# One 256-column product per node tile for P and Q, its scaling split by tiles between ACT and DVE, and Q's bias carried by rows of the edge product

### What is the reference?

```python
h  = relu(layernorm(x))                              # 6250 x 256
xf = layernorm(h @ ntm_w.T + ntm_b, norm_g, norm_b)  # 6250 x 128
edge_attr = rbf @ rtm_w.T + rtm_b                    # 106250 x 128
cat = concatenate((xf[src], xf[dst], edge_attr))
e   = layernorm(cat @ l1_w.T + l1_b, ln_g, ln_b)
m   = gelu(e) @ l2_w.T + l2_b
agg = segment_sum(m, dst)
out = x + agg @ mtn_w.T
```

### What was edited?

The four tiles of a chunk had eight products of 128 columns, all P of a chunk in one PSUM bank and all Q in another. Now each tile has one product of 256 columns, with P and Q side by side, two tiles in a bank. ACT scales the first two tiles (P and Q), DVE the other two, without a bias; ACT alone scales the last chunk's one tile. The bias of Q, divided by 16, stands in rows 80 to 95 of `win_q`, and those rows of `edge_t` are one. Each engine waits for the stores of both tables, and each store waits for both engines.

```diff
-        pq_ps = pre_ps[:, :, :].rearrange("p s (k t f) -> p s k t f", k=2, t=CT)
+        pq_ps = pre_ps[:, :, :].rearrange("p s (t f) -> p s t f", t=CT)
...
                     for t in range(tiles):
-                        for part in range(2):
-                            nc.tensor.matmul(pq_ps[0:rows, slot, part, t, :], yc_s[:, slot, t * P:t * P + rows],
-                                             ab_t[:, part * FEAT:(part + 1) * FEAT], start=True, stop=True)
+                        nc.tensor.matmul(pq_ps[0:rows, slot, t, :], yc_s[:, slot, t * P:t * P + rows], ab_t[:, :],
+                                         start=True, stop=True)
...
-                    act.wait_ge(p_out[1 - slot], slot_loaded(c, 1 - slot))
-                    for t in range(tiles):
-                        ins = nc.scalar.activation(pq_s[0:rows, 1 - slot, t, 0:FEAT],
-                                                   pq_ps[0:rows, 1 - slot, 0, t, :], ACT.Copy,
+                    for out_of in (p_out, q_out):
+                        act.wait_ge(out_of[1 - slot], slot_loaded(c, 1 - slot))
+                    for t in range(min(tiles, CT // 2)):
+                        ins = nc.scalar.activation(pq_s[0:rows, 1 - slot, t, :], pq_ps[0:rows, 1 - slot, t, :], ACT.Copy,
                                                    scale=rs[0:rows, 1 - slot, 4, CT + t:CT + t + 1])
-                    ins.then_inc(p_scaled, 1)
+                    ins.then_inc(low_scaled, 1)
...
-                    dve.wait_ge(q_out[1 - slot], slot_loaded(c, 1 - slot))
-                    for t in range(tiles):
-                        ins = nc.vector.scalar_tensor_tensor(
-                            pq_s[0:rows, 1 - slot, t, FEAT:2 * FEAT], pq_ps[0:rows, 1 - slot, 1, t, :],
-                            rs[0:rows, 1 - slot, 4, CT + t:CT + t + 1], q_bias[0:rows, :], ALU.mult, ALU.add)
-                    ins.then_inc(q_scaled, 1)
+                    for out_of in (p_out, q_out):
+                        dve.wait_ge(out_of[1 - slot], slot_loaded(c, 1 - slot))
+                    if tiles == CT:
+                        for t in range(CT // 2, CT):
+                            ins = nc.vector.tensor_scalar(
+                                pq_s[0:rows, 1 - slot, t, :], pq_ps[0:rows, 1 - slot, t, :],
+                                rs[0:rows, 1 - slot, 4, CT + t:CT + t + 1], None, ALU.mult)
+                        ins.then_inc(high_scaled, 1)
...
-                        sp.wait_ge(scaled, c + 3)
+                        sp.wait_ge(low_scaled, c + 3)
+                        if c < FULL_CHUNKS:
+                            sp.wait_ge(high_scaled, c + 3)
...
-                then_const(nc.gpsimd.memset(edge_t[:, :, :], 0.0))
+                then_const(nc.gpsimd.memset(edge_t[:, :, :], 1.0))
...
-                    copied(nc.vector.memset(win_q[64:P, :, :], 0.0))
+                    copied(nc.vector.memset(win_q[RBF_ROW:P, :, :], 0.0))
...
-                    copied(nc.vector.tensor_copy(q_bias[:, :], bias_ps))
+                    for s in range(2):
+                        copied(nc.vector.tensor_scalar(win_q[64:RBF_ROW, s, :], bias_ps[64:RBF_ROW, :],
+                                                       1.0 / (RBF_ROW - WIN), None, ALU.mult))
```

More of the change, by code:

```diff
@@ L88 @@
 N_CONSTS = 4
-EARLY_WEIGHTS, N_WEIGHTS = 9, 12
+EARLY_WEIGHTS, N_WEIGHTS = 9, 13
 N_IDX = 8
@@ L124, in bass_gnn_layer @@
         ab_t = sb("ab_t", [P, 2 * FEAT])
-        q_bias = sb("q_bias", [P, FEAT])
         ntm_bc = sb("ntm_bc", [P, 1])
@@ L238, in bass_gnn_layer @@
         pq_ready = sem("pq_ready")
-        p_scaled = sem("p_scaled")
-        q_scaled = sem("q_scaled")
+        low_scaled = sem("low_scaled")
+        high_scaled = sem("high_scaled")
         p_out = [sem("p_out0"), sem("p_out1")]
@@ L1112, in step @@
                     pe.wait_ge(yc_ready, 2 * c + 2)
-                    pe.wait_ge(p_scaled, c + 1)
-                    pe.wait_ge(q_scaled, c + 1)
+                    pe.wait_ge(low_scaled, c + 1)
+                    pe.wait_ge(high_scaled, c + 1)
                     for t in range(tiles):
-                        for part in range(2):
-                            nc.tensor.matmul(pq_ps[0:rows, slot, part, t, :], yc_s[:, slot, t * P:t * P + rows],
-                                             ab_t[:, part * FEAT:(part + 1) * FEAT], start=True, stop=True)
+                        nc.tensor.matmul(pq_ps[0:rows, slot, t, :], yc_s[:, slot, t * P:t * P + rows], ab_t[:, :],
+                                         start=True, stop=True)
                     if not (isinstance(c, int) and c < 1):
@@ L1199, in step @@
                 relu(k, slot, range(CT // 2, CT))
-            act.sem_inc(p_scaled, 2)
+            act.sem_inc(low_scaled, 2)
             over_steps(act, step)
@@ L1217, in step @@
                     if not isinstance(k, int) or k >= LAG_SCALE + 2:
-                        dve.wait_ge(p_scaled, k - LAG_SCALE + 1)
+                        dve.wait_ge(low_scaled, k - LAG_SCALE + 1)
                     nc.vector.reciprocal(r, sd).then_inc(r_step, 1)
@@ L1299, in relative @@
                                                accum_out=early_n[:, :]).then_inc(idx_done, 1)
-            dve.sem_inc(q_scaled, 2)
+            dve.sem_inc(high_scaled, 2)
             over_steps(dve, step)
@@ L1349, in store @@
                     rows = P if c < FULL_CHUNKS else LAST_ROWS
-                    for k, (table, scaled, done) in enumerate(((p_table, p_scaled, p_out),
-                                                               (q_table, q_scaled, q_out))):
-                        sp.wait_ge(scaled, c + 3)
+                    for k, (table, done) in enumerate(((p_table, p_out),
+                                                               (q_table, q_out))):
+                        sp.wait_ge(low_scaled, c + 3)
+                        if c < FULL_CHUNKS:
+                            sp.wait_ge(high_scaled, c + 3)
                         part = slice(k * FEAT, (k + 1) * FEAT)
@@ L1447, in _ @@
                 nodes_tensor(pe)
-                pe.wait_ge(p_scaled, CHUNKS + 2)
-                pe.wait_ge(q_scaled, CHUNKS + 2)
+                pe.wait_ge(low_scaled, CHUNKS + 2)
+                pe.wait_ge(high_scaled, FULL_CHUNKS + 2)
                 pe.wait_ge(idx_done, N_IDX)
```

### Where does the old version spend its time?

How to read it: one execution, slowest core, us unless ns; L and a number is a source line. 1 busy time by engine, 2 the same in 40 slices (tenths; PEclk the granted TensorE clock), 3 DMA queues, 4 the chain that set the end, 5 groups by cost and what they waited for, 6 DMA issues and landing times.

```text
span 1099.7 us, 21505 instructions
## 1 busy us (share of the span) xinstructions
PE 863.3 (79%) x5667; PEld 788.3 (72%) x5667; DVE 888.5 (81%) x3356; ACT 652.1 (59%) x2616; POOL 789.0 (72%) x845
## 2 busy tenths in 40 slices
PE   5995677878877787888878887888788878888764
PEld 3784576767767777777777776777677777777763
DVE  7876578788888888978797879787888878788884
ACT  3883555656566665666565656565566556666652
POOL 7774777777777777777777777777777776777720
PEclk9997778787888877787878778877878787888875
DMA  9974222232322323232323232232323232323220
GB/s 246 282 231 128 70 77 81 75 88 84 88 84 82 91 82 91 81 91 79 92 76 97 76 88 84 84 88 81 90 81 91 82 91 71 97 78 95 83 55 20
DMA packets 85546, 105.36 MB, mean 96 GB/s; under 512 B 27045, under 2 KB 67641, under 8 KB 85417
## 3 DMA queue, kind: packets, MB, share of 16 engines
q0 software_dynamic: 27616, 58.71, 18.8%
q1 hardware_dynamic: 56696, 45.01, 14.2%
q10 hardware_dynamic: 1104, 0.18, 0.1%
HBM read 90.95 MB, written 12.88 MB: 94 GB/s over the span
## 4 chain that ended last, share of the span: by engine, by line
PE 39%; DVE 28%; issue 12%; POOL 10%; ACT 8%; DVEq 1%; DMA 1%; ACTq 0%; SPq 0%; POOLq 0%
PE pre_ps L818 19%; DVE z L579 10%; POOL gath L463 10%; DVE z L588 5%; ACT gel L708 4%; PE agg_ps L839 4%; PE agg_ps L840 3%; DVE z L533 3%; PE agg_ps L1091 2%; PE oht_ps L356 2%; PE pre_ps L1118 2%; ACT edge_t L687 2%; DVE out_u L367 2%; DVE onehot L480 2%; PE oht_ps L862 1%
## 5 line engine op out<-in xcount | busy, mean ns | idle before, releaser
L463 POOL DMA_INDIRECT gath<-p_table,src_all x767 | 724.1, 944 | 246.0 <-issue 228.6
L818 PE MATMUL pre_ps<-win_q,edge_t 128*128 128x128 f32 x1664 | 286.7, 344 | 70.5 <-ACT edge_t L687 68.6
L818 PEld LDWEIGHTS pre_ps<-win_q,edge_t 128*128 128x128 f32 x1664 | 270.3, 254 | 79.2 <-ACT edge_t L687 79.2
L831 PE MATMUL agg_ps<-onehot,gel 128*128 128x80 f32 x1664 | 236.5, 294 | 73.8 <-ACT gel L719 68.1
L831 PEld LDWEIGHTS agg_ps<-onehot,gel 128*128 128x128 f32 x1664 | 220.8, 207 | 97.8 <-issue 49.9
L708 ACT ACTIVATE gel<-z 128x128 f32<-128x128 f32 x832 | 244.3, 298 | 31.0 <-DVE z L533 26.2
L719 ACT ACTIVATE gel<-z 128x512 f32<-128x512 f32 x208 | 126.9, 626 | 224.6 <-DVE z L588 217.7
L579 DVE SCALAR_TENSOR_TENSOR z<-z,nt,agg_ps 128x128 f32<-128x128 f32 x832 | 255.2, 341 | 0.2
L533 DVE TENSOR_TENSOR z<-pre_ps,gath 128x512 f32<-128x512 f32 x192 | 123.5, 680 | 43.7 <-DMA gath<-p_table,src_all 41.0
L708 ACT ACTIVATION_READ_ACCUMULATOR gel<-z 128x1 f32 x832 | 158.7, 191 | 0.0
L588 DVE TENSOR_TENSOR z<-z,agg_ps 128x512 f32<-128x512 f32 x208 | 142.8, 687 | 3.6
(11 more groups left out here) (118 smaller groups left out, 959.0 us busy)
## 6 DMA issues: line engine op xcount, KB each, us to landing
edge_t<-in_rbf_t SPq DMA_DIRECT2D x104, 128.0 KB
gath<-p_table,src_all POOLq DMA_INDIRECT x767
x_u<-in_x SPq DMA_DIRECT2D x51, 121.0 KB
out<-out_u SPq DMA_DIRECT2D x51, 121.0 KB
x_s<-in_x SPq DMA_DIRECT2D x12, 512.0 KB, 6.0
win_q<-q_table SPq DMA_DIRECT2D x104, 40.0 KB
p_table<-gel SPq DMA_DIRECT2D x12, 256.0 KB, 4.2
q_table<-gel SPq DMA_DIRECT2D x12, 256.0 KB, 5.6
```

The costliest lines, as they stand in the source:

```text
L463: pool.indirect_dma_start(out=gath[:, par, h, t, :], out_offset=None, in_=p_table, in_offset=bass.IndirectOffsetOnAxis(ap=(src_all[:, g * ...
L818: ins = nc.tensor.matmul(pre_ps[:, h, t * FEAT:(t + 1) * FEAT], edge_t[:, h, t * P:(t + 1) * P], win_q[:, h, :], start=True, stop=True)
L831: ins = nc.tensor.matmul(win_ps[:, h, 0:WIN], gel[:, h, t, :], onehot[:, slot, t, :], start=(t == 0 and h == 0), stop=(t == GT - 1), skip_ ...
```

### How fast was the old version?

| what | value |
|---|---|
| time, median of 3 runs (lowest to highest) | 1103.42 us (1101.87 to 1104.19) |
| profiled execution: its own time, and its span | 1101.52 us, 1099.7 us |
| busy share: PE, DVE, ACT, POOL | 79%, 81%, 59%, 72% |
| granted TensorE clock, mean of the span | 0.803 |
| first P rows gathered for edges | 95.43 us from the span's start |

### What did the forecast say?

TensorE was taken to set the node stage's pace. At most 0.5 us from the wide products and 0.2 us behind the last product summed to 0.2 to 0.7 us less: 1102.9 us, range 1100.4 to 1105.2.

### Faster or slower?

Run time stayed within half a per cent, down by 0.19%.

The changed kernel took 1099.80 us (median of 18 runs, 1098.41 to 1101.39) and the kernel before, on the same chips, 1101.76 us (18 runs, 1099.90 to 1104.19): a ratio of 0.9981, with a 95% interval from 0.9974 to 0.9988. That is 2.0 us less, between 1.3 and 2.9 us. The profiled execution of the changed kernel took 1100.87 us with a span of 1098.9 us.

A forecast was written before the change was run, and what follows sets the result against it.

The forecast's parts named there:

- within 0.2%: Whole kernel: the outcome that the time changes by no more than 0.2% either way, given a chance of 0.68.
- What the change takes from ACT and DVE becomes idle time: Steady node stage: TensorE, busy 10.70 of 10.70 us, sets the pace; ACT has 9.77 and DVE 9.05, so savings there go idle.
- Right about ACT: Steady node stage: ACT, busy 9.77 us in two chunks, does not set the pace, so work taken from it gains nothing.
- 0 to 0.04 us less per chunk: TensorE's P and Q product: eight 256-column records take 1.75 to 1.80 us against 1.79; at most 0.5 us over twelve chunks.
- Together 0.2 us less: Node stage's end, behind the last product: DVE's scaling 0.35 us shorter, last chunk's ACT operation growing from 0.38 to perhaps 0.5 us.
- Right about the edge product: Edge stage: the product keeps its shape of 128 rows, so its constant rows add no column.
- a lower granted clock: Edge stage: sixteen rows of nonzero data might make the throttle grant less; half a per cent there gives about 1108 us.

### Why was the prediction wrong: TensorE was held back by DVE, and the wide product was worth more?

The forecast was 1102.9 us, 0.5 us below the 1103.42 us of the kernel before, with a range from 1100.4 to 1105.2 us and most of the chance on "within 0.2%". Measured were 1099.80 us against 1101.76 us, a ratio of 0.9981 (0.9974 to 0.9988).

The main cause of the gain is that the node stage, which the rest of the kernel waits for, became shorter on two counts, each worth about half a microsecond in the stretch of nine chunks from the end of the third chunk's sum of squares to that of the last full chunk's, which took 45.11 us before and 44.14 us after. First, DVE's shorter scaling ended a wait of TensorE: with the whole change except the wide products (left at 128 columns) the stretch took 44.65 us, and with nothing but DVE's scaling moved behind its copy of the transposes in the old kernel 44.63 us. Second, the product of 256 columns shortened TensorE's own work by 0.06 us a chunk.

Timed runs place the gain in the node stage: the changed kernel was faster with the constant rows (0.9981, and 0.9975 in a second comparison) and with zeros in them (0.9989, 0.9981 to 0.9998), and the old node stage with the constant rows added was not (1.0008, 0.9998 to 1.0017). That the lead reaches the end is argued from the profiles: the chain of work that ended last runs through the first gather in both, and behind it 767 gathers follow at 1.249 us each with hardly a break. How much of it arrives is open: in the one pair of profiles the first gather was 1.24 us earlier and the last one 0.38 us.

- **"What the change takes from ACT and DVE becomes idle time": wrong for DVE.** TensorE was busy for 10.70 of 10.70 us in two chunks, and the forecast took that for proof that TensorE alone set the pace. It did not. DVE copies the transposes to where the y product reads them, and the timeline of the old kernel has these rows of the copy and of the y product's weight loads.

```profile
62.77 0.69 DVE L1266 COPY z<-oht_ps 128x512 f32<-128x512 f32 x1
...
63.52 0.30 PEld L1091 LDWEIGHTS agg_ps<-z,ntm_t 128*128 128x128 f32 x2
...
68.19 0.69 DVE L1266 COPY z<-oht_ps 128x512 f32<-128x512 f32 x1
...
68.94 0.30 PEld L1091 LDWEIGHTS agg_ps<-z,ntm_t 128*128 128x128 f32 x2
```

  In both steps the y product's weights are loaded 0.06 us after DVE's copy ends. There is a loop over two steps of the pipeline. From the end of a sum of squares (63.67 us) DVE and ACT need 5.27 us through the statistics, the scaling and the copy to the next y product but one (68.94 us), and TensorE needs 5.43 us from there to its sum of squares (74.37 us): 10.70 us for two chunks, where TensorE's own work at 5.27 us a chunk (its pace in the old kernel with nothing but DVE's order changed) would be 10.54. Nothing of this is idle time in the profile, since a matmul's record is longer than its slot: the four y records span up to 1.97 us in the timeline where they advance the chain by 1.83. The Trainium skill says on the page "Perfetto Trace Analysis" that the end of a TensorE instruction is estimated ("Tensor Engine Instruction (MATMUL, LD_WEIGHTS)"), and that the matmul busy share is not a good measure of how near the engine is to its limit ("Identifying the Most-Contended Engine"). The trace agrees: the busy time is 10.70 of 10.70 us both while DVE held TensorE back and after the change.

- **Right about ACT.** Moving DVE's scaling, with ACT's operations left as they were, gave 0.48 us of the stretch, the whole change without the wide products 0.46 us; and the changed kernel with DVE's scaling made as long as before, ACT keeping its shorter part, fell back to 44.79 us.

- **"0 to 0.04 us less per chunk" for the wide product: mis-sized, since the weight loads were not hidden.** It measured 0.06 us (1.79 to 1.73 us). The forecast held that columns bind at 128 as at 512, and that the weight loads, put at 0.099 us, are hidden. The weight loads of the old kernel, of the y product (512 columns), of P and Q (128) and of the sum of squares (one):

```profile
64.05 0.19 PEld L1091 LDWEIGHTS agg_ps<-z,ntm_t 128*128 128x128 f32 x1 [0.24 <-issue]
...
64.48 0.19 PEld L1091 LDWEIGHTS agg_ps<-z,ntm_t 128*128 128x128 f32 x1 [0.24 <-issue]
...
66.11 1.87 PEld L1118 LDWEIGHTS pre_ps<-ab_t,gath 128*128 128x128 f32 x16
...
67.89 0.97 PEld L1124 LDWEIGHTS agg_ps<-ones,gath 128*128 128x128 f32 x8
```

  One load takes 0.19 us and overlaps the next. The eight with one column each follow at 0.111 us ((0.97 - 0.19) / 7), the sixteen with 128 columns at 0.112 us ((1.87 - 0.19) / 15). One column or 128 makes no difference, so at 128 it is not the columns that set the pace but something that every record has, most likely its weight load; no run varied that alone. The forecast's 0.099 us was the sum of squares' 0.79 us divided by eight. From 256 columns (0.216 us a record, 1.73 / 8) to 512 (0.43 us, from 64.05 to 64.48) the columns do set it, at about 0.83 ns each. The 0.88 ns a column that the forecast found at both 128 and 512 was a coincidence: the first holds the wait for the weights, the second 0.10 us at the ends of the y product (1.82 us against four times 0.43). The Trainium skill, "TensorE: Matmul & The Clock Gate", section "Wait — 56ns, not 53.3ns?", gives a fixed cost of about 2.5 ns per matmul beside the columns; the trace agrees, since 0.216 us for 256 columns at 0.83 ns leaves about 3 ns a record.

- **The two gains don't simply add.** The loop through DVE takes 10.65 us for two chunks with the wide product and DVE's scaling as long as before (stretch 44.79 us), TensorE's own work 10.42 us. In the changed kernel TensorE's own work binds, with little room, as its timeline shows:

```profile
67.03 0.69 DVE L1266 COPY z<-oht_ps 128x512 f32<-128x512 f32 x1
...
67.79 0.30 PEld L1090 LDWEIGHTS agg_ps<-z,ntm_t 128*128 128x128 f32 x2
...
71.07 0.69 DVE L1266 COPY z<-oht_ps 128x512 f32<-128x512 f32 x1
...
73.00 0.30 PEld L1090 LDWEIGHTS agg_ps<-z,ntm_t 128*128 128x128 f32 x2
```

  The load at 67.79 us comes 0.07 us after DVE's copy, the one at 73.00 us, where DVE has less to do for the short last chunk, 1.24 us after it, and yet they are 5.21 us apart like the others. So a short lag behind a copy is no proof of a wait. By these times a shorter scaling would bring nothing more there, and less work on TensorE only until DVE holds it back again; no run tested that.

- **"Together 0.2 us less" behind the last product: wrong, nothing was gained.** From the last full sum of squares to the first gather it took 95.43 - 87.38 = 8.05 us before and 94.19 - 86.00 = 8.19 us after. DVE's scaling did become 0.25 us shorter (1.13 to 0.88 us) and ACT's last operation 0.10 us longer, as forecast in kind. But the last store of P, which the forecast left out, took 3.51 us to land instead of 3.23 us. That is not chance: it took 3.08 to 3.31 us in the three profiles with the old split of the scaling and 3.42 to 3.52 us in the five with the new one. With the new split this store is issued 0.78 us after the store of Q before it (89.14 to 89.92 us), with the old one 1.13 us (90.30 to 91.43); whether that is the reason was not tested.

- **Right about the edge product.** It kept its shape, and its rows of constants neither cost nor brought time that the runs could measure: added to the old kernel alone they gave 1.0008 (0.9998 to 1.0017). The forecast had named a lower granted clock as a way to a slower end; the mean was 0.797 there, against 0.798 in the kernel before.

- **The starting point.** The forecast subtracted 0.5 us from the median of three runs, 1103.42 us. Over 18 runs the same kernel had 1101.76 us. Of the 3.1 us between forecast and result, 1.66 us are this, the rest is the size of the gain, 1.96 us instead of 0.5. From 1101.76 us the same forecast would have been 1101.3 us with a range from about 1098.8 to 1103.6, and the result would have lain in it; and the ratio of 0.9981 falls, barely, into the "within 0.2%" that had a chance of 0.68. So a start from three runs that all lay above that median moved the number out of its range; without it, the wide range would have covered a mechanism that was wrong.

What stays open: how much of the shorter node stage reaches the end. The first gather moved by 1.24 us in one pair of profiles, but it scatters: it started at 95.43 and 95.98 us in the two profiles with the old node stage, at 94.19, 94.60 and 94.87 us in the three with the new one. The timed gain was 1.96 us (1.3 to 2.9) in one comparison and 2.8 us (1.3 to 4.2) in another; with zeros in the constant rows, the same node stage gave 1.2 us (0.2 to 2.1). A gain of 1.3 us fits all three. A part of the difference goes with the granted clock, which differs from run to run: of the 18 runs of the changed kernel, the eleven with a mean clock of at least 0.798 had a median of 1099.1 us and the other seven 1100.6 us. In the comparison that gave 2.8 us, ten of 12 runs of the changed kernel had such a clock, but only five of 17 of the kernel before. A straight line of time against clock through both sets, as an estimate, leaves 1.5 us (standard error 0.6) at equal clock, and 1.2 us (0.3) with zeros in the rows. Whether the clock makes a run longer or goes along with something else that does was not tested. At equal clock the gain needs no part from the edge stage, and no run showed a place for one.

### What carries over to other kernels?

A TensorE that is busy all the time in the profile can still be waiting: compare the length of the same step from one iteration to the next in the chain, and look whether its weight loads start a few hundredths of a microsecond behind some other engine's end. Such a lag alone is not enough, as the changed kernel had one of 0.07 us without waiting; shortening or moving the other engine's work is the test. Where a pipeline lets an engine use the result of the step before, a loop over two steps can be the bound, and work on an engine that is idle for 1.65 of 10.70 us, as DVE was, counts if it lies on that loop; moving it behind the operation that is waited for can give the same as shortening it. A matmul's rate per column should be read from records that follow each other without a break, and compared with records of one column, which show what the columns don't explain. Before a gain below 0.2% is forecast as an absolute time, more than three runs of the kernel before are needed.

### What did the runs show of the hardware that was not expected?

GpSimd issues the gathers of the edge stage at a steady pace: one gather of 128 rows each 1.249 us, 0.944 us of it busy and 0.30 us between two. In all eight profiled executions they stop once for more than a microsecond, near 923 us, and wait 1.6 to 3.1 us for DVE. They alone do not set the length of the edge stage: the chain of work that ended last follows them only to 252.7 us in the kernel before and to 251.5 us in the changed one, and then goes through TensorE, DVE and ACT. In two of the eight executions the pace was 1.251 us, which over 767 gathers is about 2 us, as much as the change itself. The group in one of them (the old kernel with the constant rows added, span 1105.4 us):

```profile
L463 POOL DMA_INDIRECT gath<-p_table,src_all x767 | 725.8, 946 | 247.2 <-issue 230.2 <-DMA p_table<-gel 10.8 <-DVE z L533 5.0
```

From the end of the last gather to the end of the span it took 44.2 to 44.5 us in four of these executions and 46.8 to 47.2 us in the other four, with 44.16 and 47.11 us for the very same changed kernel. Between these two the node stage's stretch differed by 0.02 us. What decides it was not found. From the first gather to the end of the span the eight executions took 1003.0 to 1009.4 us; this jump and the pace of the gathers are most of that, and the reason why gains in the edge stage below a microsecond can't be read from single runs here.
